# Projection with stationary weights, and operand stacks built through memory, in a fused two-block kernel

## The edit

1. The q/k/v projection makes the weights the stationary operand and streams 256 tokens, so that the result comes out transposed, with channels on partitions. Its 36 products of 256 columns replace 12 of 512 and 12 of 256.
2. ScalarE writes the high bfloat16 part and the v values straight from the bank (two strided copies a step), VectorE takes the rest (`g_rest`), ScalarE the middle part (`g_mid`), VectorE the low one (`g_low`). Each part is written to memory in runs of 64 bytes (`g_out`), and twelve reads of 512-byte runs fill the six rows of 16 partitions of `qT` and `kT` (`g_in`). The split in `b_` steps, the 64 transposes of `b_stack` and the copies of `b_stack_sb` are gone; the scale of the scores moves into the exponential. v makes its own way through memory and four transposes (`e_vt`).
3. The running sum is computed for the odd tokens alone (two products with one mask in place of four with two), and VectorE subtracts the odd row's spectrum for the even ones (`a_even`).
4. The order of the steps on all engines is new; the steps marked `:-1` are those of the next turn brought forward, and the preparation of weights is cut into steps named `w_` that stand in the order.

```diff
-CONST_COLS = 3 * P + EXPERTS
+CONST_COLS = 2 * P + EXPERTS
...
-LAG = dict(p=0, a=1, g=2, b=3, e=4, c=5)
+LAG = dict(w=0, p=0, a=1, g=2, b=3, e=4, c=5)
...
+    "g_mixt e_out_0 g_mix e_score_5 e_score_6 e_score_7 c_hid_2 e_score_8 e_out_1 e_score_9 w_turn_0:+1 "
+    "e_score_10 b_max_0 e_score_11 b_max_1 e_score_12 b_max_2 g_x2t e_out_2 b_max_3 b_max_4 e_score_13 "
+    "g_qkv_0 b_max_5 e_score_14 e_score_15 b_max_6 c_hid_3 b_max_7 a_cum b_max_8 g_qkv_1 b_max_9 b_max_10 "
+    "e_out_3 g_qkv_2 b_max_11 b_max_12 a_prt e_outt_0 e_outt_1 b_max_13 a_attn b_max_14 b_max_15 e_ont "
+    "a_xt:-1 e_wo w_turn_1:+1 c_ms e_vt:-1 c_y a_proj_0:-1 b_maxt_t c_x3t:-1 g_x1t:-1 a_proj_1:-1 "
+    "g_gate:-1 c_hid_0:-1 e_score_0:-1 e_score_1:-1 e_score_2:-1 w_gate e_score_3:-1 c_hid_1:-1 "
+    "e_score_4:-1 "
...
+    "w_gate_prod a_spectra_0 w_sign_0_3:+1 w_bias:+1 e_out_sb_1 b_max_read_0 g_norm2 b_max_read_1 "
+    "b_max_read_2 g_x2t_lo e_out_sb_2 b_max_read_3 b_max_read_4 a_spectra_1 w_scale_1:+1 b_max_read_5 "
+    "b_max_read_6 g_rest_0 b_max_read_7 a_even w_sign_1_0:+1 b_max_read_8 a_cross w_sign_1_1:+1 g_rest_1 "
+    "b_max_read_9 a_products_0 w_sign_1_2:+1 b_max_read_10 a_products_1 w_sign_1_3:+1 e_out_sb_3 "
+    "b_max_read_11 b_max_read_12 e_outt_den_0 g_rest_2 e_outt_norm_0 e_outt_den_1 b_max_read_13 "
+    "e_outt_norm_1 a_res1 b_max_read_14 g_low b_max_read_15 a_bn b_maxt_0 e_res c_ms_read a_mean b_maxt_1 "
+    "e_bn e_mean a_norm1 a_xt_lo:-1 w_qkv_split_0 w_qkv_split_1 w_qkv_split_2 w_scale_0 e_norm c_res "
+    "b_maxt_sb c_bn c_mean c_x3t_lo:-1 g_gate1_0:-1 g_gate1_1:-1 g_gate1_2:-1 g_gate1_3:-1 g_gate1_4:-1 "
+    "g_gate1_5:-1 a_sums:-1 w_sign_0_0 w_sign_0_1 w_sign_0_2 g_gate2_0:-1 g_gate2_1:-1 g_gate2_2:-1 "
+    "g_gate2_3:-1 g_gate2_4:-1 g_gate2_5:-1 g_gate2_6:-1 g_gate2_7:-1 e_out_sb_0:-1 g_res2:-1 g_bn:-1 "
+    "g_mean:-1 "
...
+    "w_load:+1 g_v_in:+1 p_load c_store:+1 g_out_0 g_v_out g_out_1 g_in_0 b_rows w_load_fc:+1 g_out_2 "
+    "g_in_1 g_in_2 w_load_proj:+1 "
...
-    scratch = nc.dram_tensor("qkv_scratch", [2, T * 3 * D], F32).ap()
+    scratch = nc.dram_tensor("qk_scratch", [3, 2 * T * D], BF16).ap()
+    v_scratch = nc.dram_tensor("v_scratch", [T * D], F32).ap()
...
-        xgT = sb("xgT", [P, SIDES, CH, P], F32R)
-        xgT_lo = sb("xgT_lo", [P, SIDES, CH, P], F32R)
+        xgT = sb("xgT", [P, CH, T], F32R)
+        xgT_lo = sb("xgT_lo", [P, CH, T], F32R)
...
-        qkv = sb("qkv", [P, SIDES, 3 * D])
-        pos = sb("pos", [P, 3, UNITS * HD])
+        qk_part = [sb(f"qk_part{n}", [P, 2 * ROWS, 2], BF16) for n in range(3)]
+        qk_rest = sb("qk_rest", [P, 2 * ROWS, 2])
+        vT = sb("vT", [P, ROWS, 2])
+        v_heads = sb("v_heads", [P, 2, T])
         xb = [sb(f"xb{k}", [P, SIDES, D]) for k in range(2)]
-        rest = sb("rest", [P, UNITS * HD])
-        q_st = sb("q_st", [P, UNITS, PARTS, HD], BF16)
-        k_st = sb("k_st", [P, UNITS, PARTS, HD], BF16)
-        v_ext = [sb(f"v_ext{k}", [P, UNITS, 2 * HD]) for k in range(2)]
+        prep_in = sb("prep_in", [P, HCH * D])
+        v_ext = sb("v_ext", [P, UNITS, 2 * HD])
...
+            def g_out(i, k, n):
+                if n == 0:
+                    sp.wait_ge(S["qkv_sb"], nth(i, PER["qkv_sb"], 3))
+                    apart(sp)
+                    if has(i):
+                        sp.wait_ge(S["qk_in"], before(i, PER["qk_in"]))
+                    apart(sp)
+                elif n == 1:
+                    sp.wait_ge(S["mid_done"], nth(i, PER["mid_done"], 1))
+                    apart(sp)
+                else:
+                    sp.wait_ge(S["low_done"], nth(i, PER["low_done"], 1))
+                    apart(sp)
+                sp.dma_start(scratch[n].rearrange("(u p n) -> p u n", p=P, n=2 * HD),
+                             flat2(qk_part[n]).rearrange("p (u n) -> p u n", n=2 * HD)).then_inc(S[PART_OUT[n]], 16)
+            def g_in(i, k, n):
+                sp.wait_ge(S[PART_OUT[n]], nth(i, PER[PART_OUT[n]], 16))
+                apart(sp)
+                if n == 0:
+                    if has(i, 2):
+                        sp.wait_ge(S["score_ready"], before(i, PER["score_ready"], back=2))
+                    apart(sp)
+                for w, (dst, parts) in enumerate(((qT[k], Q_PARTS), (kT[k], K_PARTS))):
+                    for r, part in enumerate(parts):
+                        if part == n:
+                            sp.dma_start(dst[r * HD:(r + 1) * HD, :].rearrange("d (h n) -> d h n", h=HEADS),
+                                         scratch[n].rearrange("(w h d n) -> w d h n", w=2, h=HEADS, d=HD)[w]
+                                         ).then_inc(S["qk_in"], 16)
+            def g_v_out(i, k):
                 sp.wait_ge(S["qkv_sb"], nth(i, PER["qkv_sb"], 3))
                 apart(sp)
                 if has(i):
-                    sp.wait_ge(S["pos_in"], before(i, PER["pos_in"]))
+                    sp.wait_ge(S["v_in"], before(i, PER["v_in"]))
                 apart(sp)
-                sp.dma_start(scratch[0].rearrange("(p n) -> p n", p=P),
-                             qkv[:].rearrange("p s n -> p (s n)")).then_inc(S["qkv_out"], 16)
-            def g_read(i, k):
-                sp.wait_ge(S["qkv_out"], nth(i, PER["qkv_out"], 16))
+                sp.dma_start(v_scratch.rearrange("(h p n) -> p h n", p=P, n=2 * HD),
+                             flat2(vT).rearrange("p (h n) -> p h n", n=2 * HD)).then_inc(S["v_out"], 16)
+            def g_v_in(i, k):
+                sp.wait_ge(S["v_out"], nth(i, PER["v_out"], 16))
                 apart(sp)
                 if has(i):
-                    sp.wait_ge(S["q_part"], before(i, PER["q_part"]))
+                    sp.wait_ge(S["vt_ready"], before(i, PER["vt_ready"]))
                 apart(sp)
-                if has(i):
-                    sp.wait_ge(S["k_part"], before(i, PER["k_part"]))
-                apart(sp)
-                if has(i):
-                    sp.wait_ge(S["v_ready"], before(i, PER["v_ready"]))
-                apart(sp)
-                sp.dma_start(pos[:].rearrange("p q (h f) -> p q h f", h=HEADS),
-                             scratch[0].rearrange("(q h p f) -> p q h f", q=3, h=HEADS, p=P)
-                             ).then_inc(S["pos_in"], 16)
+                sp.dma_start(v_heads[:], v_scratch.rearrange("(a p n) -> p a n", p=P, n=T)).then_inc(S["v_in"], 16)
...
             def a_cum(i, k):
                 pe.wait_ge(S["spectra"], nth(i, PER["spectra"], 2))
-                for s in range(SIDES):
-                    for r in range(SIDES):
-                        mask = masks["upto" if r <= s else "below"]
-                        ins = pe.matmul(pA[0][:, s * D:(s + 1) * D], mask, spec[:, r, :, 1, :],
-                                        start=(r == 0), stop=(r == SIDES - 1))
+                for r in range(SIDES):
+                    ins = pe.matmul(pA[0][:, D:2 * D], upto, spec[:, r, :, 1, :], start=(r == 0), stop=(r == 1))
                 ins.then_inc(S["cum_ready"], 1)
...
             def g_qkv(i, n):
                 if n:
                     pe.wait_ge(S["qkv_sb"], nth(i, PER["qkv_sb"], n))
+                    pe.wait_ge(S["rest_done"], nth(i, PER["rest_done"], n))
                 else:
+                    if i == 0:
+                        pe.wait_ge(qkv_w_ready, 1)
                     pe.wait_ge(S["x2t_lo"], nth(i, PER["x2t_lo"], 1))
-                for s in ((n,) if n < 2 else range(SIDES)):
-                    lo, hi = (0, 512) if n < 2 else (512, 768)
-                    at = s * D if n == 2 else 0
+                for half in range(2):
+                    cols = slice((2 * n + half) * P, (2 * n + half + 1) * P)
                     for c in range(CH):
-                        ins = three_passes(pA[1][:, at:at + hi - lo], (xgT[:, s, c, :], xgT_lo[:, s, c, :]),
-                                           w_qkv[:, c, lo:hi], w_qkv_lo[:, c, lo:hi],
-                                           first=(c == 0), last=(c == CH - 1))
+                        passes = ((w_qkv, xgT), (w_qkv_lo, xgT), (w_qkv, xgT_lo))
+                        for q, (w, part) in enumerate(passes):
+                            ins = pe.matmul(pA[1][:, half * T:(half + 1) * T], w[:, c, cols], part[:, c, :],
+                                            start=(c == 0 and q == 0), stop=(c == CH - 1 and q == 2))
                 ins.then_inc(S["qkv_ready"], 1)
-            def b_stack(i, g):
-                if g == 0:
-                    pe.wait_ge(S["q_stack"], nth(i, PER["q_stack"], 3))
-                    pe.wait_ge(S["q_part"], nth(i, PER["q_part"], 2))
-                    if has(i):
-                        pe.wait_ge(S["maxt_sb"], before(i, PER["maxt_sb"]))
-                if g == 4:
-                    pe.wait_ge(S["k_stack"], nth(i, PER["k_stack"], 2))
-                    pe.wait_ge(S["k_part"], nth(i, PER["k_part"], 2))
-                if g >= 2:
```

(171 more changed lines are left out.)

223 lines of the change are left out of this document (112 added, 111 removed), and 25 rows, old and new, of the table ORDER.

## What the kernel has to compute

```python
def _L0_attn_ref(x, W_q, W_kv, W_o):        # first
    q, kv = (x @ W_q.T), (x @ W_kv.T)       # reshaped to 16 heads of 16
    qf, kvf = fft(q), fft(kv)               # each normalised to length 1
    kvf = jnp.cumsum(kvf, axis=1)           # running sum over the 256 tokens
    values = ifft(qf * kvf).real
    return values @ W_o.T
...
def _L1_attn_ref(x, W_qkv, W_o):            # third
    qkv = jnp.einsum('bld,ed->ble', x, W_qkv)
    qkv = qkv.reshape(b, 3, H, L, D_H)      # raw reshape: head and token come from the flat order
    Q, K, V = (qkv[:, 0], qkv[:, 1], qkv[:, 2])
    scores = jnp.einsum('bhqd,bhkd->bhqk', Q, K) * D_H ** (-0.5)
    out = jnp.einsum('bhqk,bhkd->bhqd', jax.nn.softmax(scores, axis=-1), V)
    return out_transposed @ W_o.T
```

## Baseline

| what | before |
|---|---|
| time, median of 2 runs | 915.26 us (914.7 to 915.82) |
| the profiled execution's own time | 907.62 us |
| its span, on which the profile's shares are based | 905.8 us |
| TensorE (PE) busy | 744.2 us, 82% |
| VectorE (DVE) busy | 663.0 us, 73% |
| ScalarE (ACT) busy | 509.0 us, 56% |
| GpSimd (POOL) busy | 539.2 us, 60% |
| hardware DMA queue q1 | 111,984 packets, 38.71 MB, 20.7% of 16 engines |
| chain that ended last | PE 52%, DVE 23%, ACT 15%, POOL 5% |

### Its profile

How to read it: one execution, slowest core, us unless ns; L and a number is a source line. 1 busy time by engine, 2 the same in 40 slices (tenths; PEclk the granted TensorE clock), 3 DMA queues, 4 the chain that set the end, 5 groups by cost and what they waited for, 6 DMA issues and landing times.

```text
span 905.8 us, 16051 instructions
## 1 busy us (share of the span) xinstructions
PE 744.2 (82%) x5932; PEld 582.5 (64%) x5932; DVE 663.0 (73%) x1631; ACT 509.0 (56%) x929; POOL 539.2 (60%) x442
## 2 busy tenths in 40 slices
PE   4273567889989898989898989898989997988652
PEld 3151445576868686868686868777777776765442
DVE  2845485878888888888888888888888888757120
ACT  0021262839484849494848485858576665664620
POOL 3605050508585858686767677777767683545654
PEclk9575798989999999999999999999999999999986
DMA  6100124040404040403122131313030303030000
GB/s 193 46 13 0 52 31 83 1 83 2 71 25 71 25 71 24 71 25 69 27 56 41 51 45 45 52 39 57 36 60 36 48 22 62 36 48 1 13 13 12
DMA packets 112062, 39.73 MB, mean 44 GB/s; under 512 B 102440, under 2 KB 105456, under 8 KB 111984
## 3 DMA queue, kind: packets, MB, share of 16 engines
q1 hardware_dynamic: 111984, 38.71, 20.7%
HBM read 21.66 MB, written 16.78 MB: 42 GB/s over the span
## 4 chain that ended last, share of the span: by engine, by line
PE 52%; DVE 23%; ACT 15%; POOL 5%; issue 4%; DMA 1%; SPq 0%; POOLq 0%; ACTq 0%; DVEq 0%
PE pA L474 7%; ACT kT L808 6%; PE pB L579 6%; PE pC L682 5%; PE pC L662 4%; PE pS L601 4%; PE pA L492 4%; ACT qT L808 4%; PE pO L617 3%; PE pA L504 3%; PE pA L460 3%; PE pS L639 3%; DVE nmax L1198 2%; PE pA L518 2%; ACT pt L819 2%
## 5 line engine op out<-in xcount | busy, mean ns | idle before, releaser
L1332 POOL TENSOR_TENSOR rn<-ss,minus_half 128x16 f32<-128x16 f32 x64 | 188.5, 2958 | 70.3 <-DVE ss L1010 70.3
L819 ACT ACTIVATE pt<-pS 128x512 f32<-128x512 f32 x256 | 148.6, 608 | 97.0 <-PE pS L601 96.4
L1198 DVE TENSOR_REDUCE nmax<-pB 128x2 f32<-128x512 f32 x256 | 166.3, 684 | 27.6 <-PE pB L579 26.3
L1383 POOL TENSOR_TENSOR hid_lo<-hr,hid 128x512 fp32r<-128x512 f32 x64 | 91.3, 1426 | 15.9 <-ACT hid L859 15.9
L601 PE MATMUL pS<-qT,kT 98*128 98x256 bf16 x512 | 95.3, 281 | 2.7 <-DMA qT<-nmaxT 2.1
L579 PE MATMUL pB<-kT,qT 96*128 96x256 bf16 x512 | 89.3, 276 | 7.1 <-ACT kT L808 3.9
L1364 POOL TENSOR_TENSOR hsum<-hsum,hsq 128x512 f32<-128x512 f32 x48 | 61.1, 1273 | 48.7 <-ACT hsq L852 48.7
L1359 POOL TENSOR_TENSOR hr<-hr 128x512 f32<-128x512 f32 x64 | 71.3, 1115 | 21.6 <-ACT hr L840 21.2
L662 PE MATMUL pC<-x3T,w1T 128*128 128x256 f32 x256 | 71.9, 311 | 9.0 <-DVE x3T_lo L1257 4.9
L617 PE MATMUL pO<-pt,v_ext 128*32 128x256 f32 x1024 | 68.7, 386 | 3.9 <-ACT pt L819 3.9
L808 ACT COPY qT<-pB 96x1024 bf16<-96x1024 bf16 x64 | 61.5, 1015 | 11.6 <-PE pB L568 11.4
(11 more groups left out here) (182 smaller groups left out, 1946.2 us busy)
## 6 DMA issues: line engine op xcount, KB each, us to landing
qkv_scratch<-qkv SPq DMA_DIRECT2D x16, 768.0 KB, 3.2
pos<-qkv_scratch SPq DMA_DIRECT2D x16, 768.0 KB, 7.0
xa<-in_x SPq DMA_DIRECT2D x16, 256.0 KB, 2.8
out_y<-y SPq DMA_DIRECT2D x16, 256.0 KB, 2.0
pt<-in_wfc SPq DMA_DIRECT2D x1, 1024.0 KB, 7.7
pt<-in_wproj SPq DMA_DIRECT2D x1, 1024.0 KB, 4.8
qkv<-in_const SPq DMA_DIRECT2D x1, 512.0 KB, 3.8
x<-in_qkvT SPq DMA_DIRECT2D x2, 256.0 KB
```

Of the source, the lines that this page charges most:

```text
L819: act.activation(pt[:, (h // 4) % 2, h % 4].rearrange("p s n -> p (s n)"), pS[h % 2][:], ACT.Exp).then_inc(S["probs"], 1)
L1198: dve.tensor_reduce(nmax[:, h * SIDES:(h + 1) * SIDES], pB[h % 2][:].rearrange("p (s k) -> p s k", s=SIDES), AX.X, ALU.max, negate=True).t ...
L1332: pool.tensor_tensor(rn[:].rearrange("p s m -> p (s m)")[:, at], ss[:].rearrange("p s m -> p (s m)")[:, at], minus_half[:, at], ALU.pow).t ...
L1383: pool.tensor_tensor(hid_lo[:, 2 * g:2 * g + 2].rearrange("p c n -> p (c n)"), hr[:, g % 2, :], hid[:, 2 * g:2 * g + 2].rearrange("p c n - ...
```

## Expected

TensorE was taken to set the pace: 38.5 us busy plus 2.2 us waits makes a 40.7 us turn, 5.2 us less. Twelve or so turns give 62 us, ends and preparation 10: 915 - 72 = 843 us, range 815 to 885.

## On the chip

The kernel now needs 0.74% more time.

The change did not make the kernel faster. It took 918.04 us (median of 34) against 912.34 us (median of 33); the ratio is 1.0074, with a 95% interval of 1.0057 to 1.009, so it is slower by 0.7%. The times of single executions of the kernel before reach from 904.5 to 918.8 us, those of the changed kernel from 913.6 to 923.9 us.

What follows compares the result with a forecast made beforehand.

Steps and rivals of the forecast that it cites:

- that the turn shrinks by what TensorE sheds: Steady turn: TensorE's busy time falls from 43.4 to about 38.5 us, and the turn from 45.9 to 40.7 us.
- 2.2 us for waits: Steady turn: allowance on top of TensorE's 38.5 us busy time, giving a turn of 40.7 us.
- The stretch that was taken off the chain of waits: Gate steps, query split and stack copies, about 525.5 to 542.0 us, where the chain leaves TensorE; the change takes it apart.
- the projection itself: The q/k/v projection on TensorE: streams as many columns as before, so no time was added.
- The transposes that went: The 64 stack transposes on TensorE: removing them saves 4.4 us a turn.
- the half of the running sum: Running sum on TensorE: half of its 1.73 us goes, 0.9 us saved.
- v's transposes: Four new transposes of v on TensorE: they put back about 0.4 us.
- ScalarE gains about 2 us: ScalarE's work: loses eight copies of about 1 us and gains about 2 us.
- both stay below TensorE: ScalarE and VectorE, after their losses and gains of work, both stay below TensorE's busy time.
- The two ends: Partly filled turns at both ends, with weight preparation spread through the order: 10 us less.
- the forecast's other side: Small packets cost three times that, parts arrive late, turn 48 us, about 945 us; slower by over 2% had chance 0.08.
- the three writes in 64-byte runs: DMA queue: about 12,300 packets a batch cost 14 us and fit behind the other work.

## Looking back

### Why the prediction was wrong

The prediction was 843 us, with a turn falling from 45.9 to 40.7 us. The turn stayed at 46.2, and the kernel took 918.04 us where the one before took 912.34.

**The main cause, and the number that shows it.** The change hands the projection's results over in three steps through one bank, from TensorE to ScalarE to VectorE and back, and writes them at every third pair of places. These strided writes are slow: a ScalarE copy of 342 elements took 1.31 us, its companion of 170 elements 0.70 us, a VectorE subtraction 0.76 us. With the same elements written side by side they took 0.44, 0.31 and 0.48 us, and that edit alone brought the kernel from 1.0074 to 0.9859 of the time before (918.04 to 893.59 us, turn 46.17 to 44.90 us). Taking the extraction of the three parts (rest, middle, low) nearly away on top brought it to 0.9711 (878.8 us). The kernel before, with its splits and stacks merely left out, takes 0.9721. So leaving out the old work is worth 2.8% (25 us), and what the changed kernel carries in its place costs 3.5% (32 us). The strided writes are 2.1 points of it and the parts 1.5; each ratio is good to 0.6 points or so, and the two make up the whole within that. They are what the work costs in this order of steps, with what it pushes aside: with the writes side by side the VectorE product `prod` fell from 1.33 to 0.38 us and the low part rose from 1.27 to 2.20, as each met GpSimd's operations at another moment. The new order, the halved running sum and the way of v were not tried by themselves, and may hide costs and gains that cancel.

The Trainium skill, page "SBUF — State Buffer", section "Door 1: The DMA port swizzle", says that accesses run at full speed where at least two of them fall into one 16-byte line, that each access that crosses to a new line pays, and that a stride of up to 8 bfloat16 or 4 float32 is therefore free. The float32 writes of v here step 24 bytes and are slower (0.70 against 0.31 us), which agrees. The bfloat16 writes step 12 bytes, 6 elements, and took three times as long (1.31 against 0.44 us). The page's figure of 8 bfloat16 would have them free, and there the measurement decides; its rule of two in a line fits better, as at this step only one line in three gets two.

**The step that failed first: that the turn shrinks by what TensorE sheds.** The prediction took TensorE's 43.4 us of busy time a turn for the floor, took 4.9 us off it and allowed 2.2 us for waits. TensorE did shed 3.1 us (43.6 of 50 us busy, in a turn of 46.17, makes 40.3). But in the kernel before, with splits, transposes and copies left out altogether and nothing in their place, typical turns fell by 0.95 us only, from 45.9 to 44.95, and the whole by 25 us, where 72 were forecast and 62 of these for the turns. TensorE, VectorE, ScalarE and GpSimd each work through a fixed queue and wait on one another, and several such paths round a turn are close to each other. The stretch that was taken off the chain of waits was the longest of them by about 1 us, not by 5. The prediction also read the chain as leaving TensorE in one stretch; in the same turn it left it for another 2.6 us, to VectorE, from 509.98 us on.

**A term put at nothing: the projection itself.** The prediction left the projection's time out, as it streams as many columns as before. But 36 products of 256 columns took 10.4 us of TensorE a turn, where 12 of 512 and 12 of 256 had taken 8.3: a product of 256 columns took 0.28 to 0.30 us, one of 512 only 0.39 to 0.43. The transposes that went took 4.8 us a turn and the half of the running sum 0.9, about as forecast. With 2.1 us more for the projection and 0.6 for v's transposes, where 0.4 were put, that makes 3.0 us, close to the 3.1 that TensorE shed.

**The term that was mis-sized: ScalarE gains about 2 us.** The six hand-over copies come to 3 x (1.31 + 0.70) = 6.0 us a turn, the middle part to 1.05 and v's copy to 0.59, together 7.6 us, where the copies of the projection and of v took 2.4 before: 5.2 us more, not 2. They are also in the way of TensorE, which can't start the next projection step until the bank is read: "both stay below TensorE" was true of the busy times and said nothing of the place.

**The two ends.** The forecast had them 10 us shorter. They became 11.8 us longer in the profiled executions (7.6 up to the feed-forward sub-layer of the first batch, 4.2 after that of the twelfth). The first part went with the strided writes: with the writes side by side it was gone (250.8 to 242.8 us, before 243.2). The granted clock is lower in that part, 0.70 against 0.94 from 100 to 150 us, but it is as low with the writes side by side (0.73), so the clock does not explain the 7.6 us. Of the 4.2 us at the end, 3.0 stayed. What they are is open: the same stretch took 157.5 and 161.2 us in two kernels that differ only in the length of the runs in memory.

**GpSimd's roots.** They were not in the prediction. In the changed kernel they are 14% of the chain of waits (GpSimd as a whole 27%), in a loop of 46.2 us. Halving their width, 5.0 us less work a turn, shortened the shortest turn by 0.6 us in the changed kernel, by 0.5 with the writes side by side, and by 0.7 with the parts left out too. They are on the longest path, but it is the longest by little. A share of the chain is not what would be gained.

**DMA, the forecast's other side.** The prediction put the three writes in 64-byte runs at 14 us a batch, by the rate of one read. The row it took the rate from is of longer runs (768 KB in 6,144 runs is 128 bytes each), so that it came near is in part luck: each write of 4,096 packets of 64 bytes landed after 5.9 us. Written in runs of 2 KB each landed after 2.3 us, and the turn stayed at 46.17 us and the time at 918.0 us. That nothing would come of it was right, and the way to 945 us through the small packets did not open.

**What stays open.** The new order of the steps was not put back by itself, nor the running sum's half. With the writes side by side, the parts left out and the roots halved, the shortest turn was 43.0 us. The forecast was 2.3 us below even that. TensorE still waits there in many small pieces; which of them would have to go, and whether the new order makes them, was not tried.

### What to carry to other kernels

In a pipeline whose engines are busy for 68 to 95% of a turn, the time of a turn does not fall with the busiest engine's work, and a long stretch on the chain of waits is worth only its lead over the next path: leave it out without replacement, in one run, before building what replaces it. Price a new copy by a row with the same stride, not by its number of elements, a matmul by a row of its own width, not by the columns in all, and a hand-over through a single bank by the full round (TensorE, ScalarE, VectorE, TensorE).

### What the runs showed of the hardware

**Strided writes.** 342 elements from a bank to bfloat16 at a step of 12 bytes: 1.31 us, side by side 0.44 us. 170 float32 at a step of 24 bytes: 0.70 and 0.31 us. By these rows the step adds 2.5 ns an element in the first copy and 2.3 ns in the second, an estimate from the differences. VectorE, 342 float32 written at a step of 24 bytes, with one bfloat16 input read at 12: 0.76 and 0.48 us.

**Two narrow products cost more than a wide one.** With float32 operands and 128 rows of weights, a product of 256 columns took 0.28 to 0.30 us and one of 512 columns 0.39 to 0.43 us, at a granted clock of 0.97 to 1.00.

**VectorE stands still behind GpSimd.** With the low part cut to 16 elements a partition, that VectorE operation still took 1.15 us in each of seven turns, but 0.17 us in the first turn, at 105.96 us, where GpSimd ran nothing beside it. The timeline shows why, at 499.89 us:

```profile
499.73 1.27 POOL L1443 TENSOR_TENSOR hid_lo<-hr,hid 128x512 fp32r<-128x512 f32 x1
499.89 1.15 DVE L1239 TENSOR_TENSOR qk_part<-qk_rest,qk_part 128x16 bf16<-128x16 f32 x1
```

It ends at 501.04, just after GpSimd's at 501.00. At full width it took 1.27 us in the changed kernel, and 2.20 us with the projection's writes side by side, where it started at 507.96 us, 0.15 us after the same GpSimd operation. The next one on GpSimd started at 509.04 us, still beside it, and took 1.70 us instead of 0.73. The other way round, the VectorE product `prod` took 1.33 us in the changed kernel, where it began 0.2 us after a GpSimd operation, and 0.38 us with the writes side by side. The Trainium skill, page "SBUF — State Buffer", section "SBUF: two separate sides", says that VectorE and GpSimd share a pair of ports that one of them holds for a whole instruction while the other is blocked, for a VectorE operation with two inputs in SBUF among others. The two rows agree. So moving work by a little can change a VectorE operation's price by 1 us.

**A shorter path can cost clock.** With the roots halved, the changed kernel had a shorter shortest turn (45.5 against 46.1 us) and a longer mean (46.98 against 46.17), and took 928.7 us: after a stretch with TensorE 9.15 of 10 us busy, the granted clock was 0.67 over the next 10 us, with 7.93 busy. Its eleven turns were 45.5 us where the clock stayed at 1.00 and 47.0 to 50.3 us where it fell. In the changed kernel itself the clock was 1.00 in every 50 us stretch from 250 to 800 us. It is no rule: with the writes side by side and the parts left out the turn was shorter still, 43.68 us, at 1.00 from 250 to 750 us, and with the roots halved in the kernel before the falls that it had between 250 and 750 us were gone. The levels are 1.2 and 2.4 GHz, so 0.67 is a stretch with part of it at the lower one.
